# Edge weights moved into the gathers' blocks, and new step orders for five joined blocks of a graph kernel

### What is the reference?

```python
edge_index = jnp.stack([src, dst])
edge_index_t = jnp.stack([src, dst], axis=1)
x = _layernorm(x + _L0_gnn_ref(x, edge_index, edge_weight, gamma, beta))   # two layers:
#     norm = deg_row**-0.5 [row] * deg_col**-0.5 [col] * edge_weight
#     h = x + segment_sum(norm[:, None] * x[row], col);  x = elu(layernorm(h) * gamma + beta)
x = _layernorm(x + _L1_gnn_ref(x, edge_attr_128, edge_index_t, W_obj, b_obj, W_rel, b_rel))
#     msg = relu(obj_lin[src] + rel_lin + obj_lin[dst]);  relu(segment_sum(msg, dst))
x = _layernorm(x + _L2_gnn_ref(x, edge_index, W1_self, W1_neigh, b1, W2_self, W2_neigh, b2))
#     two layers: x @ W_self.T + (segment_sum(x[src], dst) / deg) @ W_neigh.T + b
x = _layernorm(x + _L3_gnn_ref(x, edge_index))
#     segment_sum(x[row] * deg**-0.5 [row] * deg**-0.5 [col], col)
```

### Which lines change?

It has three parts. The edge weights are worked out at the head of the VectorE and ScalarE programs of level 0's joined block, and the weights of the fourth network at the head of level 5's, so their own blocks and the barriers around them go. In the preparation the loads of the ids wait for two fills instead of nine, and the fills of `carry_in` come later on GpSimd. The plans of the five joined blocks, the plans of five update chains and the numbers in `FOLLOW` are replaced; the steps themselves stay.

```diff
-FOLLOW = {0: (848, 342, 80, 346, 87), 1: (1099, 497, 124, 500, 126), 3: (790, 341, 83, 359, 84),
-          4: (695, 434, 133, 585, 105), 5: (828, 418, 172, 640, 437)}
+FOLLOW = {0: (864, 342, 88, 352, 86), 1: (651, 511, 132, 523, 138), 3: (710, 329, 107, 397, 89),
+          4: (368, 444, 200, 501, 227), 5: (676, 577, 308, 1615, 658)}
 BESIDE_PLANS = {
...
-    1: "carry1 1173 carry2 1212 carry3 1497 carry4 1636 carry5 1599 gask 266 weigh 295 gsum 399 gcopy 464 "
-       "ends 536 turn_x 71 copy_x 134 centre1 85 square1 167 sum1 170 root1 190 norm1 194 turn1 221 "
...
+    1: "carry1 1095 carry2 1212 carry3 1371 carry4 1372 carry5 1271 gask 211 weigh 298 gsum 397 gcopy 464 "
+       "ends 531 turn_x 64 copy_x 139 centre1 97 square1 167 sum1 180 root1 190 norm1 184 turn1 221 "
...
-    4: "carry1 1182 carry2 1210 carry3 1288 carry4 1369 carry5 1299 gask 266 weigh 295 gsum 399 gcopy 464 "
...
+    4: "carry1 1049 carry2 1142 carry3 1201 carry4 1214 carry5 1096 gask 232 weigh 299 gsum 399 gcopy 464 "
...
 UPDATE_PLANS = {
...
-    5: "turn_r 0 gather 60 centre1 130 square1 400 sum1 440 root1 480 norm1 520",
+    5: "turn_r 26 gather 74 centre1 305 square1 420 sum1 452 root1 593 norm1 557",
 }
...
             @block.sync
             def _(sp):
-                sp.wait_ge(filled, 5 + US)
+                sp.wait_ge(filled, 2)
...
                 sp.wait_ge(split_out, 16)
+                sp.wait_ge(filled, 5)
                 sp.dma_start(bias3[0:3].rearrange("k b d -> k (b d)"), bias_dram).then_inc(split_in, 16)
...
-                for j in range(US):
-                    pool.memset(carry_in[j][:, :, :], 0.0).then_inc(filled, 1)
                 pool.memset(ones_sq[:, :], 1.0).then_inc(pool_done, 1)
...
                 pool.memset(eps_t[:, 1:2], EPS * EPS).then_inc(pool_done, 1)
+                for j in range(US):
+                    pool.memset(carry_in[j][:, :, :], 0.0).then_inc(filled, 1)
...
-                dve.wait_ge(filled, 5 + US)
+                dve.wait_ge(filled, 3)
...
         first_part.close()
-        with ExitStack() as ctx:
-            sem = phase_semaphores(nc, ctx, "")
...
-            @block.vector
-            def _(dve):
-                dve.tensor_tensor(tmp[:, 0, :], out_src, in_deg[:, :], ALU.mult).then_inc(v, 1)
...
+        prologues = {0: edge_weights, 5: light_weights}
         for level in range(6):
             if level in BESIDE:
-                gather_then_update(nc, locals(), level, weights[level], tables[level], dst_tables)
+                gather_then_update(nc, locals(), level, weights[level], tables[level], dst_tables, prologues.get(level))
...
-            if level == 4:
-                light_weights(nc, locals())
...
+def edge_weights(nc, env, ctx, sem):
...
+    v, a = sem("wt_dve"), sem("wt_act")
...
+    def vector(dve):
+        dve.tensor_tensor(tmp[:, 0, :], out_src, in_deg[:, :], ALU.mult).then_inc(v, 1)
...
+        dve.wait_ge(a, 2)
+        dve.tensor_tensor(w_gcn[:, :], tmp[:, 0, :], wP[:, :], ALU.mult).then_inc(v, 1)
+        dve.wait_ge(v, 22)
+
+    def scalar(act):
+        act.wait_ge(v, 1)
+        act.activation(tmp[:, 0, :], tmp[:, 0, :], ACT.Ln).then_inc(a, 1)
+        act.wait_ge(a, 1)
+        act.activation(tmp[:, 0, :], tmp[:, 0, :], ACT.Exp, scale=-0.5).then_inc(a, 1)
+
+    return vector, scalar
...
+        weigh_first = prologue(nc, env, ctx, sem) if prologue else None
         block = ctx.enter_context(nc.Block())
...
         @block.vector
         def _(dve):
+            if weigh_first:
+                weigh_first[0](dve)
+
...
         @block.scalar
         def _(act):
+            if weigh_first:
+                weigh_first[1](act)
+
```

More of the change, by code:

```diff
@@ L1165, in gnn_kernel @@
         first_part.close()
-        with ExitStack() as ctx:
-            sem = phase_semaphores(nc, ctx, "")
[L1169 to L1175, removed]
-            @block.vector
-            def _(dve):
-                dve.tensor_tensor(tmp[:, 0, :], out_src, in_deg[:, :], ALU.mult).then_inc(v, 1)
[L1180 to L1208, removed]
-                dve.wait_ge(v, 17)
-                dve.tensor_tensor(first_src, first_src, edge_no[:, :], ALU.subtract).then_inc(v, 1)
-                dve.wait_ge(v, 18)
-                dve.tensor_tensor(first_src, first_src, tmp[:, 2, :], ALU.mult).then_inc(v, 1)
-                dve.wait_ge(v, 19)
-                dve.tensor_tensor(first_src, first_src, edge_no[:, :], ALU.add).then_inc(v, 1)
-                dve.wait_ge(v, 20)
-                dve.tensor_copy(idx_lvl[:, :], first_src).then_inc(v, 1)
-                dve.wait_ge(a, 2)
-                dve.tensor_tensor(w_gcn[:, :], tmp[:, 0, :], wP[:, :], ALU.mult).then_inc(v, 1)
-            @block.scalar
-            def _(act):
-                act.wait_ge(v, 1)
-                act.activation(tmp[:, 0, :], tmp[:, 0, :], ACT.Ln).then_inc(a, 1)
-                act.wait_ge(a, 1)
-                act.activation(tmp[:, 0, :], tmp[:, 0, :], ACT.Exp, scale=-0.5).then_inc(a, 1)
@@ L1236, in gnn_kernel @@
                 update_rows(nc, locals(), level, dst_tables)
-            if level == 4:
-                light_weights(nc, locals())
-def light_weights(nc, env):
-    info, tmp, w_light = env["info"], env["tmp"], env["w_light"]
-    with ExitStack() as ctx:
-        sem = phase_semaphores(nc, ctx, "_light")
-        v, a = sem("light_dve"), sem("light_act")
-        block = ctx.enter_context(nc.Block())
-        @block.vector
-        def _(dve):
-            dve.tensor_scalar(w_light[:, :], info[:, 1, :, 2], 1.0, None, ALU.max).then_inc(v, 1)
-            dve.wait_ge(v, 1)
-            dve.tensor_tensor(tmp[:, 1, :], info[:, 0, :, 2], w_light[:, :], ALU.mult).then_inc(v, 1)
-        @block.scalar
-        def _(act):
-            act.wait_ge(v, 2)
-            act.activation(tmp[:, 1, :], tmp[:, 1, :], ACT.Ln).then_inc(a, 1)
-            act.wait_ge(a, 1)
-            act.activation(w_light[:, :], tmp[:, 1, :], ACT.Exp, scale=-0.5).then_inc(a, 1)
+def edge_weights(nc, env, ctx, sem):
+    (starts, in_deg, tmp, w_mean, edge_no, info, dstP, idx_out, idx_lvl, w_gcn, wP, ET, HI, EP) = (
+        env[k] for k in ("starts", "in_deg", "tmp", "w_mean", "edge_no", "info", "dstP",
+                         "idx_out", "idx_lvl", "w_gcn", "wP", "ET", "HI", "EP"))
+    v, a = sem("wt_dve"), sem("wt_act")
+    SEVENTH = 2 ** 16 // G + 1
+    assert all(t * SEVENTH >> 16 == t // G and t * SEVENTH < 2 ** 24 for t in range(ET))
+    at_i = ctx.enter_context(nc.sbuf_tensor("at_i", [P, 3, ET], I32))
+    at_f = ctx.enter_context(nc.sbuf_tensor("at_f", [P, 2, ET], F32))
+    out_src, in_src, first_src = info[:, 0, :, 2], info[:, 0, :, 1], info[:, 0, :, 0]
+    def vector(dve):
+        dve.tensor_tensor(tmp[:, 0, :], out_src, in_deg[:, :], ALU.mult).then_inc(v, 1)
+        dve.reciprocal(w_mean[:, :], in_deg[:, :]).then_inc(v, 1)
+        dve.tensor_scalar(starts[:, :], starts[:, :], -float(4 * HI * LO), float(4 * HI * LO), ALU.mult,
+                          ALU.add).then_inc(v, 1)
+        dve.tensor_scalar(tmp[:, 2, :], in_src, 0.5, None, ALU.is_gt).then_inc(v, 1)
+        dve.tensor_scalar(edge_no[:, :], edge_no[:, :], float(EP), None, ALU.add).then_inc(v, 1)
+        dve.tensor_copy(at_i[:, 0, :], first_src).then_inc(v, 1)
+        dve.wait_ge(v, 6)
+        dve.tensor_tensor(starts[:, :], starts[:, :], dstP[:, :], ALU.add).then_inc(v, 1)
+        dve.tensor_scalar(at_i[:, 1, :], at_i[:, 0, :], P - 1, None, ALU.bitwise_and).then_inc(v, 1)
+        dve.tensor_scalar(at_i[:, 2, :], at_i[:, 0, :], P.bit_length() - 1, None, ALU.logical_shift_right
+                          ).then_inc(v, 1)
+        dve.wait_ge(v, 9)
+        dve.tensor_copy(idx_out[:, :], starts[:, :]).then_inc(v, 1)
+        dve.tensor_copy(at_f[:, :, :], at_i[:, 1:3, :]).then_inc(v, 1)
+        dve.wait_ge(v, 11)
+        dve.scalar_tensor_tensor(out=first_src, in0=at_f[:, 0, :], scalar=float(G), in1=at_f[:, 1, :],
+                                 op0=ALU.mult, op1=ALU.add).then_inc(v, 1)
+        dve.tensor_scalar(at_f[:, 1, :], at_f[:, 1, :], float(SEVENTH), None, ALU.mult).then_inc(v, 1)
+        dve.wait_ge(v, 13)
+        dve.tensor_copy(at_i[:, 0, :], at_f[:, 1, :]).then_inc(v, 1)
+        dve.wait_ge(v, 14)
+        dve.tensor_scalar(at_i[:, 0, :], at_i[:, 0, :], 16, None, ALU.logical_shift_right).then_inc(v, 1)
+        dve.wait_ge(v, 15)
+        dve.tensor_copy(at_f[:, 0, :], at_i[:, 0, :]).then_inc(v, 1)
+        dve.wait_ge(v, 16)
+        dve.scalar_tensor_tensor(out=first_src, in0=at_f[:, 0, :], scalar=float(GW - G), in1=first_src,
+                                 op0=ALU.mult, op1=ALU.add).then_inc(v, 1)
+        dve.wait_ge(v, 17)
+        dve.tensor_tensor(first_src, first_src, edge_no[:, :], ALU.subtract).then_inc(v, 1)
+        dve.wait_ge(v, 18)
+        dve.tensor_tensor(first_src, first_src, tmp[:, 2, :], ALU.mult).then_inc(v, 1)
+        dve.wait_ge(v, 19)
```

(21 more changed lines are left out.)

### What did one profiled run look like?

One profiled execution on the slowest core, in us unless ns is written; L12 is line 12 of the kernel. 1 busy time (PEld: TensorE's weight loads), 2 busy tenths in 40 slices (PEclk: granted clock), 3 DMA queues, 4 the chain that ended last, 5 costly groups with the idle time before them and its releaser, 6 DMA issues. The chain is left out here.

```text
span 3986.0 us, 67720 instructions
## 1 busy us (share of the span) xinstructions
PE 3217.3 (81%) x24692; PEld 2863.7 (72%) x24692; DVE 2817.5 (71%) x3601; ACT 2415.5 (61%) x3788; POOL 2343.2 (59%) x2097
## 2 busy tenths in 40 slices
PE   5968899958878699788699668998889987899652
PEld 5956777747768588677699657886578877788552
DVE  6967788848877588778355678883288876888531
ACT  0037799937757588677366238884488843788210
POOL 5774678737743577122666437773177731774476
PEclk9978999979999899999899889999899998999875
DMA  2343577647767455375688675647656496564541
GB/s 71 100 141 111 195 252 246 220 172 262 269 244 271 151 186 190 134 262 204 195 255 250 207 274 173 199 139 247 217 180 199 134 337 252 172 196 139 191 148 52
DMA packets 310954, 780.75 MB, mean 196 GB/s; under 512 B 73823, under 2 KB 102705, under 8 KB 310712
## 3 DMA queue, kind: packets, MB, share of 16 engines
q1 hardware_dynamic: 245112, 667.11, 47.5%
q0 software_dynamic: 62720, 101.20, 10.7%
q10 hardware_dynamic: 2880, 9.18, 0.6%
HBM read 467.64 MB, written 312.10 MB: 196 GB/s over the span
## 5 line engine op out<-in xcount | busy, mean ns | idle before, releaser
L1414 POOL DMA_INDIRECT ring<-level,idx_lvl x784 | 866.0, 1105 | 563.8 <-POOLq L266 326.1
L494 DVE TENSOR_REDUCE small<-buf 128x7 f32<-128x896 f32 x560 | 602.7, 1083 | 362.8 <-ACT buf L427 326.7
L360 PEld LDWEIGHTS psum<-center,buf 128*128 128x128 f32 x5880 | 707.0, 197 | 151.0 <-issue 82.2
L360 PE MATMUL psum<-center,buf 128*128 128x128 f32 x5880 | 743.9, 283 | 88.5 <-ACT buf L422 72.3
L351 PE MATMUL psum<-ident,buf 128*128 128x128 f32 x4312 | 583.5, 283 | 252.0 <-DMA buf<-in_x_dram 92.8
L351 PEld LDWEIGHTS psum<-ident,buf 128*128 128x128 f32 x4312 | 494.9, 145 | 307.2 <-DVE buf L488 100.6
L455 ACT ACTIVATE buf<-psum,cols 128x896 f32<-128x896 f32 x560 | 595.9, 1098 | 90.6 <-PE psum L351 89.5
L427 ACT ACTIVATE buf<-psum 128x896 f32<-128x896 f32 x420 | 383.5, 916 | 249.6 <-PE psum L360 248.1
L488 DVE TENSOR_TENSOR buf<-psum,small 128x896 f32<-128x896 f32 x448 | 479.8, 1082 | 35.4 <-ACT small L447 34.1
L515 DVE SCALAR_TENSOR_TENSOR buf<-buf 128x896 f32<-128x896 f32 x252 | 270.7, 1087 | 86.3 <-ACT buf L455 85.2
L2032 DVE TENSOR_TENSOR buf<-psum,extra 128x896 f32<-128x896 f32 x168 | 182.5, 1086 | 192.0 <-PE psum L1901 117.0
(11 more groups left out here) (207 smaller groups left out, 6083.9 us busy)
## 6 DMA issues: line engine op xcount, KB each, us to landing
level<-buf SPq DMA_DIRECT2D x280, 448.0 KB, 3.2
extra<-sums SPq DMA_DIRECT2D x168, 448.0 KB, 4.8
buf<-level SPq DMA_DIRECT2D x168, 448.0 KB, 5.5
sums<-extra SPq DMA_DIRECT2D x140, 448.0 KB, 6.1
buf<-in_x_dram SPq DMA_DIRECT2D x112, 448.0 KB, 5.3
out_dram<-buf SPq DMA_DIRECT2D x112, 448.0 KB, 2.9
extra<-match SPq DMA_DIRECT2D x105, 448.0 KB, 5.5
ring<-match SPq DMA_DIRECT2D x35, 448.0 KB
```

Of the source, the lines that this page charges most:

```text
L360: mm = pe.matmul(ps(j)[:, at], B(j, k)[:, at], m, start=not bias, stop=not bias or last_of_bank(t))
L494: step(dve.tensor_reduce(small[:, j, 4 if last else 0, :], wide(B(j, 5 if last and not source else 2)), AX_X, ALU.add))
L1414: pool.indirect_dma_start(out=rows[n % IN][:, k * P:(k + 1) * P], out_offset=None, in_=table, in_offset=bass.IndirectOffsetOnAxis(ap=idx_l ...
```

### How fast was the old version?

| what | value |
|---|---|
| median of 3 executions | 4001.34 us (3997.2 to 4002.31) |
| profiled execution, its own time | 3987.92 us |
| its span in the trace | 3986.0 us |
| mean granted TensorE clock | 0.934 |
| PE busy | 3217.3 us (81%) |
| PEld busy | 2863.7 us (72%) |
| DVE busy | 2817.5 us (71%) |
| ACT busy | 2415.5 us (61%) |
| POOL busy | 2343.2 us (59%) |
| POOL row gathers from a level (L1414) | 866.0 us busy, 784 instructions |
| POOL scatter to the output (L1886) | 192.8 us busy, 196 instructions |

### Faster or slower?

Faster: a run takes 1.2% less time than it did.

The changed kernel takes 3952.47 us (median of four executions, 3945.39 to 3953.42) against 3999.46 us beside it: a ratio of 0.9878, 95% interval 0.9861 to 0.9895, or 47 us less. The profiled execution has a span of 3943.7 us, 42.3 us less than the span of before.

What follows compares the result with a forecast made beforehand. Three bounds were taken: id loads behind fills in the preparation, small weight blocks standing alone, and PE idle at handovers. Fixed terms of 17.6 us plus 27 us from new orders made 45 us: 3956 us, range 3912 to 3990 us.

Steps and rivals of the forecast that it cites:

- The preparation: Before level 0: id loads waiting for two fills start at about 1.8 instead of 8.55 us, all preparation 6.8 us earlier.
- The joined weights: Before levels 0 and 5: loads, turns and gathers run beside the weights, saving 8.5 and 2.3 us.
- The handovers: Dense to update, levels 1, 4, 5, 3: earlier updates close half of level 1's hole (11 us), others 8, 5, 3: 27 us.
- The steady iterations: Reordered steady iterations of the joined blocks: counted as nothing.
- The other side: Five blocks: update steps too early block dense steps, each losing 7 us, 4019 us in all; slower given chance 0.07.

### Why was the prediction right in its sum and wrong in where half of it lay?

The prediction was 3956 us in a range of 3912 to 3990; the kernel takes 3952.47 us. It had two parts. The smaller one, 17.6 us for earlier loads of the ids and for the two blocks of weights, held. The larger one, 27 us from handovers where the update starts earlier between dense steps, held only in its total: the handovers gave 7.7 us and the steady iterations of level 0, counted as nothing, gave about 16. That the two misses nearly cancel is luck.

**The main cause of the outcome.** Of 42.3 us less in the span, 17.5 us are idle time in front of the work (fills ahead of the first loads, and two small blocks in which nothing but weights ran), 16.2 us are level 0, and the remaining levels together give 8.6 us. Level 0 gained through its dense plan, the order of the steps that run beside the edge gathers: that plan alone, with all else of the orders old, took the level, from its first dense store on, from 397.3 to 382.9 us, and 384.7 us is what it takes with the whole change. About half of this is one cause. SyncE issues transfers in the order of its program; in each iteration the load of the third edge group's rows stood behind a store that waits for the last step (`norm4`) of a dense group, so VectorE waited for the rows, 12.7 us in the level. With only the number that places the loads moved, so that this one stands ahead of the store, the wait was 0 and the level 6.5 us shorter. With that number left and the store moved behind the load instead, the three waits were gone too and the last dense store came 4.3 us sooner, though the update behind it took 4.4 us longer. With all new orders but two loads of an iteration put behind stores, the wait was 25.2 us and the level 17.4 us longer than with the whole change. The other 6 to 8 us of the level belong to the retimed steps of the dense plan together, which were not separated further. A second wait hangs on the same queue: GpSimd's gathers into the ring wait until SyncE has stored the rows gathered before, 8.6 us with all old orders, 5.4 us with the loads' number alone moved, none with the new dense plan, and none with the store moved. How much of the rest that is, no run shows.

**The preparation: right in the step, its size shown only roughly.** The prediction put 6.8 us on loading the ids before the fills. The first load moved from 8.55 to 1.76 us, and by one pair of traces 6.3 us of that reached the weights of the edges. Six traces with the early loads reach them at 839.7 to 851.3 us, against 850.1 in the one trace before, so this term by itself is known no closer than that spread.

**The joined weights: right.** For working out the weights beside the first loads of a level instead of in blocks of their own, 8.5 and 2.3 us were predicted. The 8.85 us between the first instruction of the edge weights and the first node load, and the 2.34 us before level 5, went whole: the loads now go out with the weights, and VectorE is done with the edge weights at 852.34 us, before the dense chain calls it at 854.87. With the joined weights and early loads alone, all orders old, the kernel took 3972.84 us, a ratio of 0.9954 (0.9939 to 0.9969), or 18.4 us (12.4 to 24.4) for the whole of these two terms, where 17.6 us were predicted.

**The handovers: wrong.** The step read the plan's numbers as a gain: FOLLOW, which places the update's first steps between the last dense steps, brings the update forward by 0.45, 0.33, 0.15 and 0.08 of an iteration in levels 1, 4, 5 and 3, so 11, 8, 5 and 3 us of idle PE would be filled. Measured from load to load they gained 6.7, -2.5, -0.3 and 3.8 us, 7.7 us instead of 27. The update did start earlier. Against the kernel with all old orders its first step came 9.5, 12.9, 6.1 and 1.5 us sooner after the level's first dense store; but from the first to the last of its 28 groups it then took 1.1, 14.2 and 7.3 us longer in levels 1, 4 and 5, and 2.2 us less in level 3. Runs with old dense steps showed what FOLLOW does by itself. In level 1, with the carry between tiles of edges moved along, the update's first step came 6.1 us sooner, its 28 groups took 205.9 us instead of 198.8 us, and the last dense store came 14.7 us later; the block took 507.0 us against 505.0 us. In level 5 the new FOLLOW alone made the block 7.1 us longer (552.8 against 545.7 us). So most of what the update's early steps gained was paid for by the dense steps and the later groups around them. Only level 1's whole new set, dense steps included, brought 7 us there (497.7 against 505.0 us), and the handover's two windows show 5.5 us more of busy PE in 80 us where 11 were expected. Which of the new dense steps it needs is open.

**The steady iterations: wrong in level 0, right elsewhere.** "For the reordered steady iterations I count nothing" was the step that missed level 0. Its iterations fell from about 69 to 65.5 us (from the node loads at 909.6, 978.5 and 1048.0 before, and 892.3, 957.9 and 1023.0 after). In levels 1, 3, 4 and 5 nothing was the right count: from the first dense store to VectorE's ends of the last edge group they took 237.6 to 238.2 us in all seven traces, with old and new plans. In level 0 the same stretch fell from 210.7 us with all old orders to 195.0. The row that would have shown it was in the trace of the kernel before: VectorE idle 12.7 us ahead of the weighting in level 0, released by the load of the source rows. That a wait is released by a load, and that the load starts within 0.9 us of the end of another group's `norm4`, is readable there. The Trainium skill, in "DMA: Bandwidth & Descriptors", section "Rules for kernel authors", says to issue a transfer early and wait for it late; here the trace agrees, with 4.96 us of wait where the rows were asked for 8.3 us before their weighting began, and none where, after the change, the load of the same group came 13.9 us ahead.

**The other side: in part.** Steps put too early that block others were named as what could eat up the gain, at 7 us for each block. Losses of that size came where a part of the new orders ran without the rest: 7.1 us in level 5 with FOLLOW alone, 7.0 us in level 4 with all new orders but FOLLOW, 10.9 us in level 3 with the new update plan alone. In the changed kernel levels 4 and 5 lost 2.5 and 0.3 us, within the spread of such blocks.

### What carries over to other kernels?

Where one engine issues both loads and stores, look for a wait that ends with a load, and then at what that engine issued just before it: a store that waits for compute holds back every load behind it, and here one number that moved the load ahead of it took 6.5 us from the level. A shift in an order is worth the idle time it lands in, not the shift; in a handover between two phases on busy engines, look at when both phases end, not at when the second starts. The two small blocks between barriers were worth nearly their whole length here, as the next block's first loads need none of their results. New orders are not a sum of parts: parts of this set, run without the rest, made three levels 7 to 11 us slower.

### What was not expected of the hardware?

With the same old orders level 1 reached its first dense store 72.6 us after its first load in the trace before and 77.3 us in the run with all old orders. The granted clock of TensorE was 0.69 and 0.61 of full speed in the first 30 us, behind the barrier where PE had stood idle, and then 1.00 and 0.92 in the next 43 us, so the second execution had more time at the lower of the two levels (1.2 and 2.4 GHz). All seven traces show it in this level: 72.3 to 72.6 us in the three whose clock was 1.00 in the 40 us behind the first 30, 75.3 us at 0.94, and 77.2 to 77.4 us at 0.92. That the clock sets the time, and does not only go with it, was not tried. Comparing blocks from a mark behind that start took about half of the spread out: level 1 with old dense steps, FOLLOW and carry differs by 5.6 us from load to load over three traces, and by 3.1 us from the first store.
